# Narrow attention: where the two maxima of a slot stand, and who stores the queries

### What is the reference?

```python
Q = (query @ W_q.T).reshape(b, q_len, 16, 8).transpose(0, 2, 1, 3)   # K, V alike from the context
scores = jnp.einsum('bhqd,bhkd->bhqk', Q, K) * scale
scores = scores + -_slopes(16)[None, :, None, None] * dist[:, None, :, :]
scores = jnp.where(mask[:, None, :, :] == 0, -jnp.inf, scores)
m = jnp.max(scores, axis=-1, keepdims=True)
e = jnp.exp(scores - m)
attn = e / (1.0 + jnp.sum(e, axis=-1, keepdims=True))
out = jnp.einsum('bhqk,bhkd->bhqd', attn, V)
return out.transpose(0, 2, 1, 3).reshape(b, q_len, 128) @ W_o.T
```

### What does the change do?

A slot issues the maximum of head 1 first, then the scores and masks of head 0, the scores and masks of head 1, and last the maximum of head 0; VectorE reads in the order 1, 0. The stores of query chunks 1 to 3 go from ScalarE's queue to SyncE's: chunk 1 ahead of the slots, chunks 2 and 3 in the first two steps, and GpSimd splits chunks 2 and 3 there too, after its masks. The context load has its own semaphore, awaited only where the values are made. The cast of the slopes goes from GpSimd to ScalarE, after the first rounding of layer 1's int8 product.

```diff
--- before.py
+++ after.py
@@ -1503,7 +1503,10 @@
         pool.tensor_copy(p1, self.posr[:]).then_inc(cut, 1)
         pool.wait_ge(cut, 4)
         pool.tensor_tensor(p2, self.posr[:], p1, ALU.subtract).then_inc(cut, 1)
-        pool.tensor_copy(self.slopes_b[:], self.slopes[:]).then_inc(self.slopes_cut, 1)
+
+    def scalar(self, act):
+        act.wait_ge(self.const_in, 32)
+        act.copy(self.slopes_b[:], self.slopes[:]).then_inc(self.slopes_cut, 1)
 
 
 class MaskConstants:
@@ -1583,14 +1586,14 @@
 
         extremes, stats_done, aggr_done = ph.sem("extremes"), ph.sem("stats_done"), ph.sem("aggr_done")
         n_keys = 2 * len(RUNS) + 6 * cfg.slopes
-        n_loads = n_keys + 2 + 1
-        n_first = 2 * N_COPIES + 1
+        n_loads = n_keys + 2
+        n_first = 2 * N_COPIES
         biased, split_first, split = ph.sem("biased"), ph.sem("split_first"), ph.sem("split")
         q_stored = [ph.sem(f"q_stored{n}") for n in range(NCHUNK)]
         q_scr = nc.dram_tensor(f"{cfg.name}_queries", [B, N_COPIES, P, S], BF16).ap()
         query_made, bias_scaled, bias_made, row_done = (ph.sem(n) for n in ("query_made", "bias_scaled", "bias_made", "row_done"))
         mask_in, maskT_in = ([ph.sem(f"{n}{i}") for i in range(RING)] for n in ("mask_in", "maskT_in"))
-        loaded = [ph.sem(f"loaded{i}") for i in range(RING)]
+        loaded, context_in = ([ph.sem(f"{n}{i}") for i in range(RING)] for n in ("loaded", "context_in"))
         masked, masked_T, crossed = ph.sem("masked"), ph.sem("masked_T"), [ph.sem(f"crossed{i}") for i in range(RING)]
         max_scored, max_read = ph.sem("max_scored"), ph.sem("max_read")
         max_turned, max_negated, max_split = ph.sem("max_turned"), ph.sem("max_negated"), ph.sem("max_split")
@@ -1686,7 +1689,7 @@
                         nb.load_positions(sp, u, r, loaded[r])
 
                 def load_context(u):
-                    sp.dma_start(cT[u % RING][:], io["ctxT"][:, u * S2:(u + 1) * S2]).then_inc(loaded[u % RING], 16)
+                    sp.dma_start(cT[u % RING][:], io["ctxT"][:, u * S2:(u + 1) * S2]).then_inc(context_in[u % RING], 16)
 
                 def load_queries(u):
                     sp.wait_ge(q_stored[u // 2], 16 * N_COPIES)
@@ -1715,6 +1718,8 @@
                 load_keys(1)
                 load_context(1)
                 load_queries(1)
+                sp.wait_ge(split, 4)
+                store_queries(sp, 1)
                 cross_masks(0)
                 load_maskT(1)
                 for v in range(B):
@@ -1733,6 +1738,9 @@
                         load_maskT(v + 2)
                     if v + 1 < B:
                         cross_masks(v + 1)
+                    if v + 2 < NCHUNK:
+                        sp.wait_ge(split, 4 * (v + 2))
+                        store_queries(sp, v + 2)
                     maxima(v, 1)
                 if cfg.q_bias:
                     sp.dma_start(res.w3[:], io["L3_wT"]).then_inc(last_in, 16)
@@ -1807,14 +1815,15 @@
                         pool.tensor_tensor(res.X[:, t, :], res.X[:, t, :], bias_tile[:], ALU.add).then_inc(bias_added, 1)
 
                 own_masks(0)
-                for n in range(1, NCHUNK):
-                    split_queries(n)
+                split_queries(1)
                 turned_masks(0)
                 own_masks(1)
                 for v in range(B):
                     split_max(v, 0)
                     if v + 1 < B:
                         turned_masks(v + 1)
+                    if v + 2 < NCHUNK:
+                        split_queries(v + 2)
                     if cfg.q_bias:
                         bias_batch(v)
                     split_max(v, 1)
@@ -1865,8 +1874,8 @@
 
                     back = M_SETS if first and s < LAG else 1
                     if not (first and s < M_SETS):
-                        pe.wait_ge(max_read, v * HEADS * QT + QT * (s - back) + j + 1)
-                    elif s == 1 and j == 0:
+                        pe.wait_ge(max_read, v * HEADS * QT + QT * (s - back) + 2 - j)
+                    elif s == 1 and j == 1:
                         pe.wait_ge(biased, NCHUNK + 1)
                     group = slice(j * GROUP_ROWS, j * GROUP_ROWS + rows)
                     n = GROUP_ROWS
@@ -1881,7 +1890,7 @@
                     pe.wait_ge(max_read, (v * HEADS + (half + 1) * HALF) * QT)
                     pe.transpose(psX[0:HALF * QT, 0:P], mx[r][:, half * HALF * QT:(half + 1) * HALF * QT], res.ident[:]).then_inc(max_turned, 1)
 
-                def score(w, r, s, first):
+                def score_waits(w, s, first):
 
                     if first and s == 0:
                         pe.wait_ge(max_read, QT * (LAG - 1))
@@ -1890,24 +1899,25 @@
                         pe.wait_ge(max_in_other[s // HALF], 48 * (w + 1))
                     if not (first and s < 2):
                         pe.wait_ge(exped, w * HEADS + s - 1)
+                def score_half(r, s, j):
+
+                    n = GROUP_ROWS
+                    group = slice(j * n, j * n + rows + 3)
                     for k in range(2):
                         at = (s % 2 * 2 + k) * P
-                        for j, c in ((0, 0), (0, 1), (1, 0), (1, 1)):
-                            n = GROUP_ROWS
-                            group = slice(j * n, j * n + rows + 3)
+                        for c in range(2):
                             pe.matmul(psE[s % 2][c * n:(c + 1) * n, j, k, :], k_op[r][group, s // 2, at + c * n:at + (c + 1) * n], q_op[r][group, s // 2, :],
                                       start=(k == 0), stop=False, tile_position=(j * n, c * n), skip_group_check=True)
 
-                def mask(r, s):
+                def mask_half(r, s, j):
 
                     n = GROUP_ROWS
-                    for j in range(2):
-                        group = slice(j * n, (j + 1) * n)
-                        for c in range(2):
-                            keys = maddT[r] if c == j else maddT_cross[r]
-                            last = pe.matmul(psE[s % 2][c * n:(c + 1) * n, j, :, :], res.identb[group, group], keys[group, s % 2 * 2:s % 2 * 2 + 2, :],
-                                             start=False, stop=True, tile_position=(j * n, c * n), skip_group_check=True)
-                    last.then_inc(scored, 1)
+                    group = slice(j * n, (j + 1) * n)
+                    for c in range(2):
+                        keys = maddT[r] if c == j else maddT_cross[r]
+                        last = pe.matmul(psE[s % 2][c * n:(c + 1) * n, j, :, :], res.identb[group, group], keys[group, s % 2 * 2:s % 2 * 2 + 2, :],
+                                         start=False, stop=True, tile_position=(j * n, c * n), skip_group_check=True)
+                    return last
 
                 def weigh(w, r, quad, t, first):
                     if t == 0:
@@ -1935,14 +1945,18 @@
                         w, at, es = scored_now(v, r, s)
                         take_exp = after_first or s >= LAG
                         first = not inner and v == (0 if s >= LAG else 1)
+                        if take_max:
+                            maximum(v, r, s, 1, not inner and v == 0)
                         if take_exp:
                             if es == 0:
                                 pe.wait_ge(crossed[at], 32 * (w // RING + 1))
-                            score(w, at, es, first)
-                            mask(at, es)
+                            score_waits(w, es, first)
+                            score_half(at, es, 0)
+                            mask_half(at, es, 0)
+                            score_half(at, es, 1)
+                            mask_half(at, es, 1).then_inc(scored, 1)
                         if take_max:
-                            for j in range(2):
-                                maximum(v, r, s, j, not inner and v == 0)
+                            maximum(v, r, s, 0, not inner and v == 0)
                         if cfg.q_bias and not inner and v == 0 and s == 2:
                             spread_bias()
 
@@ -1972,6 +1986,7 @@
                                 turn_maxima(v, r, 0)
                             if s == V_SLOT:
                                 pe.wait_ge(max_negated, 2 * v + 1)
+                                pe.wait_ge(context_in[r], 16 * (turn + 1))
                                 for t in range(KT):
                                     last = pe.matmul(psX[:, t * P:(t + 1) * P], cT[r][:, t * P:(t + 1) * P], wv[:], start=True, stop=True)
                                 last.then_inc(v_made, 1)
@@ -1995,9 +2010,6 @@
                     act.activation(tos[n], froms[n], ACT.Identity, bias=bqs[:] if cfg.q_bias else 0.0, scale=cfg.scale).then_inc(biased, 1)
                     if n == 1:
                         first_rows(act, 1)
-                for n in range(1, NCHUNK):
-                    act.wait_ge(split, 4 * n)
-                    store_queries(act, n)
                 if cfg.q_bias:
```

(7 more changed lines are left out.)

### What does the profiler show before the change?

One profiled execution on the slowest core, in us unless ns is written; L12 is line 12 of the kernel. 1 busy time (PEld: TensorE's weight loads), 2 busy tenths in 40 slices (PEclk: granted clock), 3 DMA queues, 4 the chain that ended last, 5 costly groups with the idle time before them and its releaser, 6 DMA issues. The chain is left out here.

```text
span 1523.7 us, 33033 instructions
## 1 busy us (share of the span) xinstructions
PE 1329.0 (87%) x11864; PEld 747.8 (49%) x11872; DVE 1000.3 (66%) x3093; ACT 807.3 (53%) x1190; POOL 763.1 (50%) x727
## 2 busy tenths in 40 slices
PE   5999968827999999999845799999899957999994
PEld 4444454713666666666642344344567723444432
DVE  4988844156766676667475577676455776777766
ACT  3777723335655565656421666567443214666664
POOL 4776613522766676667726445352150057665631
PEclk9999988966999999999955799999799976999997
DMA  4566635436324431440036344330220034233200
GB/s 149 195 226 227 235 125 174 122 128 247 130 82 153 153 132 63 152 153 1 2 51 179 93 114 100 101 86 4 57 46 1 1 72 110 55 62 72 55 6 29
DMA packets 93965, 157.80 MB, mean 104 GB/s; under 512 B 18409, under 2 KB 63620, under 8 KB 90223
## 3 DMA queue, kind: packets, MB, share of 16 engines
q1 hardware_dynamic: 76456, 121.47, 26.7%
q10 hardware_dynamic: 12480, 30.29, 5.5%
q0 software_dynamic: 4880, 4.04, 1.3%
HBM read 99.16 MB, written 50.62 MB: 98 GB/s over the span
## 5 line engine op out<-in xcount | busy, mean ns | idle before, releaser
L2105 DVE CUSTOM_DVE_ANT_0 a_junk<-a_psM,a_madd 128x512 bf16<-128x512 f32 x480 | 313.2, 686 | 109.9 <-issue 105.5
L2048 ACT ACTIVATE a_probs<-a_psE 128x1024 f32<-128x1024 f32 x256 | 262.0, 1024 | 124.0 <-PE a_psE L1908 123.0
L2492 DVE TENSOR_REDUCE a_mx<-a_psM 128x1 f32<-128x512 f32 x236 | 148.2, 669 | 124.5 <-PE a_psM L2316 124.5
L2453 ACT ACTIVATE a_probs<-a_psE 128x1024 f32<-128x1024 f32 x128 | 130.9, 1025 | 85.6 <-PE a_psE L2338 82.3
L2286 POOL TENSOR_TENSOR a_half_sum<-a_probs 128x1024 f32<-128x1024 f32 x64 | 150.9, 2358 | 32.7 <-ACT a_probs L2453 32.7
L1920 PE MATMUL a_psO<-a_probs,narrow_values 128*32 128x256 f32 x2048 | 163.9, 394 | 1.8 <-ACT a_probs L2048 1.1
L1874 PE MATMUL a_psM<-narrow_k_op,narrow_q_op 57*64 57x512 bf16 (+1 forms) x960 | 146.5, 405 | 18.2 <-DMA a_cT<-in_ctxT 10.3
L2334 PE MATMUL a_psE<-a_qT,a_kT 64*128 64x256 f32 x1024 | 133.9, 381 | 0.0
L2350 PE MATMUL a_psO<-a_probs,a_values 128*64 128x256 f32 x1024 | 124.6, 385 | 0.8 <-ACT a_o_raw L2437 0.8
L2474 DVE RECIPROCAL a_o_raw<-a_o_raw 128x256 f32<-128x256 f32 x64 | 111.4, 1741 | 11.0 <-ACT a_o_raw L2437 11.0
L1898 PE MATMUL a_psE<-narrow_q_op,narrow_k_op 60*64 60x256 bf16 (+1 forms) x2048 | 109.4, 287 | 6.6 <-DMA narrow_q_op<-a_max_parts 5.8
(11 more groups left out here) (396 smaller groups left out, 2735.7 us busy)
## 6 DMA issues: line engine op xcount, KB each, us to landing
wide_k<-a_k_stage SPq DMA_DIRECT2D x32, 512.0 KB, 2.6
a_k_part<-wide_k SPq DMA_DIRECT2D x64, 256.0 KB, 3.6
wide_v<-a_v_stage SPq DMA_DIRECT2D x24, 512.0 KB, 3.9
a_kT<-wide_k ACTq DMA_DIRECT2D x6, 2048.0 KB
a_values<-wide_v ACTq DMA_DIRECT2D x6, 2048.0 KB
keys<-a_parts SPq DMA_DIRECT2D x96, 64.0 KB
narrow_k_op<-keys SPq DMA_DIRECT2D x30, 192.0 KB
narrow_q_op<-a_queries SPq DMA_DIRECT2D x28, 192.0 KB
```

Of the source, the lines that this page charges most:

```text
L2048: act.activation(probs[:, head:head + 2, k:k + 2, :], psE[es % 2][:], ACT.Exp).then_inc(exped, 1)
L2105: dve.tensor_tensor_reduce(junk[j][:], max_bank(s, j, first), madd[r][:, t, :], 1.0, -3.0e38, ALU.add, ALU.max, mx[r][:, max_place(h, t):m ...
L2453: act.activation(probs[p % 2][:, :, 2 * half:2 * half + 2, :], psE[half][:], ACT.Exp).then_inc(exped, 1)
L2492: dve.tensor_reduce(mx[r][:, at:at + 1], max_bank(2 * p + t, j, first), AX.X, ALU.max).then_inc(max_read, 1)
```

### What were the times without the change?

| what | before |
|---|---|
| time, median of 3 | 1514.68 us (1513.16 to 1520.35) |
| the profiled execution's own time | 1525.43 us |
| its span in the trace | 1523.7 us |
| PE busy | 1329.0 us (87%) |
| DVE busy | 1000.3 us (66%) |
| ACT busy | 807.3 us (53%) |
| POOL busy | 763.1 us (50%) |
| mean granted TensorE clock | 0.913 |

### What was expected?

Bounds: ScalarE's queue at each narrow attention's start, then TensorE with gaps waiting for VectorE. 18 + 7.5 - 2 + 3 + 22 = 48.5 us off 1514.7 gave 1466 us, 8 in 10 between 1442 and 1488.

### What happened to the run time?

Faster: a run takes 3.1% less time than it did.

The kernel after takes 1469.22 us, the median of 4 runs (1466.52 to 1476.39), against 1517.51 us for the kernel before on the same chips (1513.16 to 1520.81): ratio 0.9691, 95% interval 0.9644 to 0.9738. Measured once more beside later experiments, the same kernel gave 0.9716 (0.9691 to 0.9742).

A forecast was written before the change was run, and what follows sets the result against it.

The forecast's parts named there:

- Slots: VectorE's reads hold the second maximum back; half a slot apart they do not; 22 us.: Steady slots of both narrow attentions: TensorE's load for the second maximum waits for VectorE's read; spacing counted as 22 us.
- The bound of 62 us: Slots of both layers, about 400 us: the most that removing the waits for VectorE's read could be worth.
- The matmuls of a slot still overlap on the array.: TensorE in the slots: matmul work stays the same if the pairs on different rows still overlap.
- Stores off ScalarE's queue: layer two's first scores 18 us sooner.: Start of layer two: values filled early, ScalarE negates at about 828, first scores at about 833.5; 18 us less.
- by the same 5.4 us of splitting and row copies: Start of layer two: from negation to first scores was to take 5.4 us, as in the kernel before.
- The charge of 2 us for GpSimd's and SyncE's delays: Before the first masks: GpSimd's splits and SyncE's extra stores between its maxima rows were to cost 2 us.
- Layer three 7.5 us sooner.: Start of layer three: stores hold ScalarE until 1264.95, maxima would be ready at 1257.3; some 7.5 us go.
- Context wait and slopes' cast together 3 us, an estimate.: Separate context wait and slopes' cast moved off GpSimd: together 3 us saved, by estimate.
- Slower, 1565 us, if maxima and score halves did not overlap.: Strongest way to slower: each of 256 slots pays 0.3 us more, 77 us against 26.5 saved; slower overall 0.03.
- the small parts: The separate context wait and the slopes' cast off GpSimd, put at 3 us together.

### Why was the prediction right, and where a step was off?

The forecast was 1466 us (1442 to 1488) and the kernel took 1469.22, where the kernel before took 1517.51. The main cause of the gain is the new order of a slot: with VectorE's two reads half a slot apart, TensorE no longer waits for the second. That order alone took 28.8 us off the kernel before (1489.38 for 1518.22). All the rest alone, above all the query stores moved from ScalarE's queue to SyncE's, took 20.2 us off (1497.99).

- **Slots: VectorE's reads hold the second maximum back; half a slot apart they do not; 22 us.** Right. With the order changed alone, the stretches from first score to last exponential in the two layers shrank from 222.6 and 221.3 us to 212.6 and 209.1, 22.2 us together, at a granted clock that was no higher (0.97 and 0.96 for 0.98 and 0.98), and the whole kernel by 27 (interval 19 to 34 by its ratio). In the slots read one by one, one that waited took 1.81 us and one that did not 1.35; in the kernel after two took 1.34 and 1.38. With the order put back alone the stretches were 221.9 and 222.4 us. The bound of 62 us, all waits of 400 us, was far from reached: idle time before score and maximum loads fell by 14.5 us in 160, not by 24.8. The 22 us were a discount on that bound without a working of their own, so that they came so close is in part luck.
- **The matmuls of a slot still overlap on the array.** Right: 0.78 us from a slot's first load to weighing before, 0.77 after. With the scores of both heads alternating in the program as they used to and only the maxima apart, the kernel took 1473.32 us, the same ratio; by the recorded starts the array ran the same sequence there, so this does not test a lost overlap. The Trainium skill's page "TensorE: Matmul & The Clock Gate" (The mechanism) says that tiles on different rows overlap, and that matmuls nevertheless start and end in program order. These slots agree with the first. With the second the recorded starts do not: a mask of one head starts at 881.57 us and two scores of the other, issued ahead of it, at 881.67, and the measurement decides.
- **Stores off ScalarE's queue: layer two's first scores 18 us sooner.** This is the term that was mis-sized: 8.4 us. Its first half held. ScalarE negated the maxima 0.5 us after TensorE had turned (transposed) them, for 18.2 before. The second half, "by the same 5.4 us of splitting and row copies", failed: from negating to the first score it took 14.7 us. The 9.3 us more are four parts: GpSimd split 3.1 us after the negation instead of 0.3, as it was at a mask; SyncE issued the rows of maxima 4.9 us after the split began instead of 1.7, behind its stores; issuing them took 3.3 us instead of 2.1; and the score came 3.4 us after the last issue instead of 1.3. The 5.4 us was read where the DMA engines stood idle, after ScalarE had held the start up for 18 us; with the start closed up, the same rows meet the other engines' work and the loads of the next batch element. SyncE's queue is only part of it: with the stores of the second of four query chunks moved behind the rows, which were then issued 3.3 us sooner, the start shortened by only 1.6 us, because the rows now took 7.6 us from the last issue to the score, and the second mask copy, which the score also awaits, landed only 1.9 us before it. Moving the next mask load too gave 0.5 us more. That the transfers issued ahead of the copies and the rows are what is left was argued from these landings and not tried by taking them away.
- **The charge of 2 us for GpSimd's and SyncE's delays** was the same misjudgement: it should have been the 9.3 us above in layer two.
- **Layer three 7.5 us sooner.** 5.2 us, and 6.9 with the stores behind the rows. The freed ScalarE gave what was forecast: the maxima were turned 11.0 us after the first maximum instead of 18.5, 7.6 us sooner, and ScalarE had sat idle for 8.75 us before it negated them. From the turning to the first score it then took 8.3 us instead of 5.9.
- **Context wait and slopes' cast together 3 us, an estimate.** 5.8 us: 1.3 and 1.2 us before the two first maxima, which no longer wait for the context load, and 3.3 us in the int8 product.
- **Slower, 1565 us, if maxima and score halves did not overlap.** They do, by the 0.77 us above.

The total held because two shortfalls, 9.6 us in layer two's start and 2.3 in layer three's, were met by 2 us already charged, by 2.8 us more from the small parts, and by slots that gave 22 to 29 us for the 22 forecast. That they cancel so nearly is luck. The gain itself is known to about 5 us: measured again the kernel took 1476.13 us beside 1518.98, 42.9 us less.

The int8 product's 3.3 us is worth its rows. Kernel before (timeline; the second row is GpSimd's cast of the slopes):

```profile
778.21 3.33 DVE L2629 TENSOR_SCALAR q_xr<-res_X,res_mv,q_x_factor 128x128 f32<-128x128 f32 x4
...
782.62 3.78 POOL L1506 CAST q_slopes_b<-q_slopes 9x4096 bf16<-9x4096 f32 x1
...
783.40 3.86 DVE L2629 TENSOR_SCALAR q_xr<-res_X,res_mv,q_x_factor 128x128 f32<-128x128 f32 x4
```

Kernel after:

```profile
769.07 1.81 DVE L2641 TENSOR_SCALAR q_xr<-res_X,res_mv,q_x_factor 128x128 f32<-128x128 f32 x4
769.47 3.60 ACT L1509 CAST q_slopes_b<-q_slopes 9x4096 bf16<-9x4096 f32 x1 [1.10 <-DMA q_slopes<-in_c_slopes]
...
772.75 1.95 DVE L2641 TENSOR_SCALAR q_xr<-res_X,res_mv,q_x_factor 128x128 f32<-128x128 f32 x4
...
775.07 1.11 DVE L2641 TENSOR_SCALAR q_xr<-res_X,res_mv,q_x_factor 128x128 f32<-128x128 f32 x4
```

The same four operations of VectorE take 1.11 us alone, 1.81 to 3.33 beside short GpSimd operations and 3.86 with the long cast beside them; one of the four then took 3.09 us and ended 0.1 us after the cast. ScalarE had a gap of 5.48 us there and took the cast in 3.60. From ScalarE's second rounding to its third it took 4.77 us before and 2.21 after; this 2.6 us of the 3.3 is the cast's. The rest stands ahead of it, where the short GpSimd operations fell differently beside the first four (3.33 and 1.81 us). The Trainium skill's page "SBUF — State Buffer" (SBUF: two separate sides) says that VectorE and GpSimd share a pair of ports, and that a VectorE operation in a two-port mode, or with two inputs in SBUF, and a GpSimd operation each hold it for a whole instruction; the 3.09 us under the cast of 3.78 agree with it.

### What carries over to other kernels?

Where two engines hand two banks back and forth, try the two producers at opposite ends of the slot, not side by side: here the consumer then freed each bank while the producer did something else, for 27 us of 1518. A latency read behind a long stall was measured with empty queues: when the stall goes, the work piled up behind it comes at once, so charge the chain after it with what the other engines and the DMA queues will then be doing. A wait's name in a sum tells who came last, not who cost time; compare the single gaps with the one that stands at that place anyway. And an order in the program need not be the order on the array: read the starts before taking an edit for a test.

### What did the runs show of the hardware?

- The issue time of the same DMA varied: the six stores of one query chunk took SyncE 7.14 us in the kernel after (1.19 us each; DMA engines 75% busy meanwhile), the same six 4.85 us (0.81 each; 68%) when they came 8 us later. On ScalarE's queue the eighteen before took 20.75 us (1.15 each; 97%) in layer two and 16.93 us (0.94 each; 91%) in layer three. That the traffic is the reason is a reading; nothing here varied it alone.
- Earlier issue was mostly no earlier landing: the second of two mask copies landed after 6.1 us when the pair was issued from 820.5, at 827.2, and after 12.1 us when the pair was issued from 814.2, at 827.0. GpSimd's rows of maxima, 2 KB each, landed in 1.5 to 1.7 us in the kernel before, with the DMA engines idle, and in up to 5.8 us in the busy start with the stores moved. What stood ahead of them is the likely reason, and was not taken away in any run. The Trainium skill's page "DMA: Bandwidth & Descriptors" (Queues, rings and completion order) says that a semaphore's increment lands only after all earlier writes of that DMA engine, across its queues; that these small rows, on GpSimd's own queue, were held up to 5.8 us agrees with it, without proving it.
- Matmuls on different rows of the array did not start in program order: two kernels whose programs order scores and masks of the two heads differently show the same sequence of recorded starts in nearly every slot (90 of 95 and 85 of 90 in 160 us).
